# Queries of the first token group in the key-value stage of a linear-attention kernel

## The chip, the cores and the metric

The kernel runs on one core of a Trainium2 chip. The metric is the device time of one execution in microseconds (us). Engines: PE is TensorE, DVE VectorE, ACT ScalarE, POOL GpSimd, SP SyncE (here it only starts DMA transfers). PEld is PE's weight load.

## The reference

3125 tokens of 256 values pass a graph convolution, four transformer layers with linear attention (8 heads of 32), and a top-1 mixture of 8 experts. The change lies in the four layers:

```python
def _linear_attn(x, Wq, Wk, Wv, Wo, bo):
    split = lambda t: t.reshape(b, n, HEADS, DH).transpose(0, 2, 1, 3)
    q = softmax(split(x @ Wq) * scale, axis=-1)     # over the 32 values of a head
    k = softmax(split(x @ Wk) * scale, axis=-2)     # over all tokens
    v = split(x @ Wv)
    context = einsum('bhnd,bhne->bhde', k, v)
    out = einsum('bhnd,bhde->bhne', q, context)
    return out.transpose(0, 2, 1, 3).reshape(b, n, dm) @ Wo + bo

for i in range(DEPTH):
    x = x + _linear_attn(layernorm(x), ...)
    x = x + gelu(layernorm(x) @ W1 + b1) @ W2 + b2
x = x + gnn(xn) + mix(xn)
x = x + moe(layernorm(x))
```

The context sums over all tokens, so no token's attention can start before the keys and values of all 25 tiles are in.

## The kernel before

Tokens lie in 25 tiles of 125 (T), which form 5 groups of 5 tiles (G, TG). Each float32 factor is split in two float16 halves, high (H, written by ACT) and low (L, the rest, written by DVE), and `three` issues three products per block: high by high, high by low, low by high.

Each engine has its own program, written out by hand; semaphores join them. A layer has these stages:

- **Key-value stage**, `keys(l)`, which for layers 1 to 3 ends the pass of the layer before. For each tile, `kv` multiplies with the key and value weights into a PSUM bank (PA, two of them in turn). ACT takes the exponential of the keys (EF) and the high half of the values (VH), DVE writes the halves of the exponentials (EH, EL) and the low half of the values (VL), and `context` adds their product to PC. EF, EH and EL lie in the memory of QS, where the queries stand in the other stages. Beside the first 13 tiles (PEEL), `split` turns this layer's other weights into halves. The other 12 tiles are a hardware loop of four tiles (PER). The stage of layer 0 (`first`) also normalises X, sends the node table for the gathers to DRAM (`normal`, `table`, `table_low`) and copies X transposed (`own`).
- **Middle**, `mid(l)` and the start of `layer(l)`. The context is closed, divided by the key sums (RS, CN), transposed, split (CTH, CTL) and multiplied with the output weights (CWH, CWL). The query chain of group 0 stands beside it and behind it: product `q` into PH (two banks), `q_max` on DVE (maximum and difference into QS), `q_exp` on ACT for all five tiles at once, `q_norm` on DVE (sum, reciprocal, product), `q_t` on PE (transposes into PT, two banks), `q_hi` on ACT and `q_low` on DVE (halves into QTB). Then `attn` on PE and `x1` on DVE (residual and LayerNorm of group 0).
- **Start of the body**: query products and `q_max` of group 1, in turn with the transposes of the LayerNorm's output (`z2_t`, `z2_hi`, `z2_low`), in the order of START.
- **Body**, once for each group: 16 feed-forward units, whose products PE writes to PH and whose Gelu ACT computes twice (once for either half), with the graph gathers' products, the next group's query chain and attention among them; then the second feed-forward product `y`. Groups 1 and 2 are a hardware loop; the layers 0 to 2 are one too, with the next layer's key-value stage at its end.

`biases(l, part)` are small products of the next layer's biases. Lines of the rows: L1600 `three`, L1626 `biases`, L1699 `context`, L1705 the closing products of the context, L1712 its transposes, L1726 `q`, L1736 `q_t`, L1747 `attn`, L1757 `z2_t`; on DVE L1056, L1058 and L1060 EH, EL and VL, L1082 CWL, L1090 and L1092 `q_max`, L1100 to L1102 `q_norm`, L1107 `q_low`, L965 LayerNorm output; on ACT L723 the keys' exponential, L732 CWH, L736 `q_exp`, L745 `z2_hi`.

PE's side of the middle:

```python
def mid(l):
    for h in range(KD):
        ins = pe.matmul(PC[h][:, 0:129], ZR[:, 0:128], ZR[:, 0:129], start=False, stop=True, ...)
    ins.then_inc(ctx_end, 1)
    q(0, l * G, 0)
    q(0, l * G, 1)
    pe.wait_ge(cn_done, (l + 1) * KD)
```

## Time and profile before

| | us |
|---|---|
| median of 3 runs | 1761.77 (1760.89 to 1761.95) |
| the profiled execution's own time | 1757.66 |
| its span, first to last instruction | 1755.7 |
| PE busy | 1470.9 (84%) |
| DVE busy | 1254.5 (71%) |
| ACT busy | 769.7 (44%) |
| POOL busy | 672.7 (38%) |
| DMA, mean rate | 65 GB/s |

The time of an execution includes a little before and after its span. A row of the timeline reads: start, duration, engine, line, operation, tile written <- tiles read, shape; x2 means that two like instructions are joined; in brackets stands how long the engine had been idle and what ended that. "issue" is a wait for which the profile shows no releaser.

### The profile page before, as it was taken

To read this page: it belongs to the slowest core of one execution; us is meant where nothing else is said; L and a number is where in the kernel's file an instruction comes from. 1 tells how busy PE (TensorE), PEld (TensorE's weight loads), DVE (VectorE), ACT (ScalarE), POOL (GpSimd) and SP (SyncE) were. 2 spreads that over 40 slices of the span, in tenths; PEclk is the share of its full clock that TensorE was granted. 3 is DMA by queue.
4 is the path that set the end of the run, shared out by engine and by line. 5 is a ranking of instruction groups with operands and counts; after the bars stand their busy time and mean duration, and the time that the engine had idled before them with its cause. 6 is when DMAs were issued, how large, how long until landed. Compare 5 with 4: busy or idle time off the path is not lost.

```text
span 1755.7 us, 36164 instructions
## 1 busy us (share of the span) xinstructions
PE 1470.9 (84%) x11885; PEld 1185.8 (68%) x11885; DVE 1254.5 (71%) x3806; ACT 769.7 (44%) x1706; POOL 672.7 (38%) x816
## 2 busy tenths in 40 slices
PE   4876789899897998997879899887999897569996
PEld 3654567787666776785658787655888776547774
DVE  7468778787576787865678787667777749857774
ACT  6555345344341445542344444342544432237763
POOL 2000344345500444552004445500455531439987
PEclk9999889999897999998989999998999997579998
DMA  5002411112210121221102212300122422464541
GB/s 131 1 25 83 136 53 57 44 57 61 85 49 2 46 58 49 61 62 55 50 4 58 62 54 61 91 10 1 49 61 79 118 40 60 121 163 122 154 110 27
DMA packets 70819, 114.62 MB, mean 65 GB/s; under 512 B 20290, under 2 KB 50822, under 8 KB 70648
## 3 DMA queue, kind: packets, MB, share of 16 engines
q0 software_dynamic: 33936, 68.55, 14.2%
q1 hardware_dynamic: 36712, 43.97, 8.6%
q8 instruction: 86, 1.41, 0.3%
q14 instruction: 85, 0.70, 0.1%
HBM read 97.25 MB, written 17.78 MB: 66 GB/s over the span
## 4 chain that ended last, share of the span: by engine, by line
PE 53%; DVE 19%; issue 9%; ACT 7%; DVEq 1%; DMA 0%; POOL 0%; POOLq 0%; ACTq 0%; SPq 0%
PE PA L1600 24%; PE PH L1600 15%; PE PC L1878 3%; ACT HFB L759 2%; DVE HLB L1553 2%; PE PC L1699 1%; DVE ZN L965 1%; PE PT L1736 1%; DVE HLB L1140 1%; PE PT L1670 1%; PE PT L1757 1%; ACT HHB L756 1%; ACT HFB L898 1%; PE PA L1747 1%; PE PA L1660 1%
## 5 line engine op out<-in xcount | busy, mean ns | idle before, releaser
L623 POOL DMA_INDIRECT GB<-node_table,IB x400 | 394.9, 987 | 91.3 <-issue 73.9
L1600 PE MATMUL PH<-Z2B,W1H 128*128 128x250 f16 (+2 forms) x1536 | 348.7, 315 | 31.2 <-DVE Z2B L1131 17.4
L621 POOL TENSOR_TENSOR PPAD<-PPAD 128x1 f32<-128x1 f32 x200 | 47.5, 237 | 677.3 <-PE PC L1878 667.2
L1600 PE MATMUL PA<-W2H,HHB 128*125 128x256 f16 (+1 forms) x928 | 253.4, 273 | 1.0
L1600 PE MATMUL PA<-W2H,HLB 128*125 128x256 f16 (+1 forms) x928 | 252.9, 273 | 0.0
L1600 PE MATMUL PA<-W2L,HHB 128*125 128x256 f16 (+1 forms) x928 | 252.9, 273 | 0.0
L1600 PE MATMUL PH<-Z2B,W1L 128*128 128x375 f16 (+2 forms) x768 | 241.4, 314 | 0.0
L1600 PEld LDWEIGHTS PH<-Z2B,W1H 128*128 128x128 f16 x1536 | 141.7, 99 | 120.4 <-ACT HFB L759 32.9
L756 ACT ACTIVATE HHB<-PH,B1C 128x375 f16<-128x375 f32 (+1 forms) x320 | 167.7, 524 | 76.1 <-PE PH L1600 75.0
L745 ACT ACTIVATE Z2B<-PT 128x250 f16<-128x250 f32 x100 | 34.5, 379 | 374.9 <-PE PT L1757 374.6
L1140 DVE TENSOR_TENSOR HLB<-HFB,HHB 128x375 f16<-128x375 f32 (+1 forms) x320 | 151.0, 480 | 25.6 <-ACT HFB L759 25.3
L759 ACT ACTIVATE HFB<-PH,B1C 128x375 f32<-128x375 f32 (+1 forms) x320 | 166.1, 519 | 0.1
L1600 PE MATMUL PA<-KVH,ZB 128*125 128x512 f16 x400 | 140.5, 393 | 1.1 <-issue 1.1
L1600 PEld LDWEIGHTS PA<-W2H,HHB 128*125 128x125 f16 (+1 forms) x928 | 126.6, 136 | 3.9 <-DVE HLB L1553 2.5
L1600 PEld LDWEIGHTS PA<-W2L,HHB 128*125 128x125 f16 (+1 forms) x928 | 126.5, 136 | 0.3
L1600 PEld LDWEIGHTS PA<-W2H,HLB 128*125 128x125 f16 (+1 forms) x928 | 126.5, 136 | 0.0
L1146 DVE SCALAR_TENSOR_TENSOR X<-PA,X 125x256 f32<-125x256 f32 (+1 forms) x100 | 41.9, 419 | 99.4 <-PE PA L1600 99.4
L1600 PEld LDWEIGHTS PH<-Z2B,W1L 128*128 128x128 f16 x768 | 75.8, 99 | 39.7 <-issue 3.7
L1878 PE MATMUL PC<-OH,GB 128*128 128x96 f16 x1600 | 101.0, 206 | 1.7 <-DVE RF L994 1.7
L1670 PE MATMUL PT<-ID,ZN 125*128 125x125 f32 x200 | 48.6, 351 | 58.4 <-DVE ZN L965 41.8
L1878 PEld LDWEIGHTS PC<-OH,GB 128*128 128x128 f16 x1600 | 90.2, 98 | 7.4 <-issue 2.5
L1600 PE MATMUL PH<-QOH,ZB 128*125 128x256 f16 x400 | 91.1, 297 | 0.0
(309 smaller groups left out, 3462.2 us busy)
## 6 DMA issues: line engine op xcount, KB each, us to landing
AB<-in_L_ffn_w SPq DMA_DIRECT2D x8, 1024.0 KB, 10.3
ZB<-in_L_ffn_w SPq DMA_DIRECT2D x8, 1024.0 KB, 8.9
GB<-node_table,IB POOLq DMA_INDIRECT x400
SW<-in_L_mix_W SPq DMA_DIRECT2D x4, 1024.0 KB, 8.2
HHB<-in_L_mix_W SPq DMA_DIRECT2D x4, 1024.0 KB, 6.1
dispatched<-OH POOLq DMA_DIRECT2D x16, 249.9 KB, 5.9
QTB<-dispatched SPq DMA_DIRECT2D x8, 451.5 KB
X<-in_x SPq DMA_DIRECT2D x5, 560.0 KB
```

The costliest lines, as they stand in the source:

```text
L621: pool.tensor_tensor(PPAD[:, 2 + q:3 + q], PPAD[:, 0:1], PPAD[:, 1:2], ALU.add)
L623: pool.indirect_dma_start(out=GB[:, s, i, :], out_offset=None, in_=TAB, in_offset=bass.IndirectOffsetOnAxis(ap=IB[:, 2 * q + i:2 * q + i + ...
L745: act.activation(Z2H[:, :, j * P:(j + 1) * P], halves(PT[j % 2][:, 0:2 * P]), ACT.Copy).then_inc(t2_hi, 1)
L756: act.activation(HH[:, f, t0 * P:(t0 + tn) * P], PH[u % 2][:, 0:tn * P], ACT.Gelu, scale=1.0 / WS, bias=B1C[:, f:f + 1]).then_inc(hh_done, 1)
L759: act.activation(HF[:, u % RING, 0:tn * P], PH[u % 2][:, 0:tn * P], ACT.Gelu, scale=1.0 / WS, bias=B1C[:, f:f + 1]).then_inc(gelu_done, 1)
L898: act.activation(HE[:, f % 3, :], PH[f % 2][:, 0:CP], ACT.Relu, scale=1.0 / WS, bias=EB1[:, ds(e * NF + f, 1)]).then_inc(er_done, 1)
L1140: dve.tensor_tensor(HL[:, f, cols], HF[:, u % RING, 0:tn * P], HH[:, f, cols], ALU.subtract).then_inc(hl_done, 1)
L1146: dve.scalar_tensor_tensor(tile(g, j), PA[(j + 1) % 2][0:P, 0:D], 1.0 / WS, tile(g, j), ALU.mult, ALU.add).then_inc(x2_done, 1)
L1553: dve.tensor_tensor(HL[:, f, 0:CP], HE[:, f % 3, :], HH[:, f, 0:CP], ALU.subtract).then_inc(ehl_done, 1)
L1600: ins = pe.matmul(o, st(a, c), mv(b, c), start=(start and n == 0), stop=(stop and n == 3 * k - 1), **kw)
L1670: ins = pe.transpose(PT[j % 2][:, h * P:(h + 1) * P], ZN[:, j, h * 128:(h + 1) * 128], ID[0:P, 0:P])
L1878: ins = pe.matmul(PC[q // 2 % 2][:, h * W:(h + 1) * W], GB[:, s, i, c:c + 128], OH[:, 2 * q + i, :], start=(h + q % 2 + i + part == 0), st ...
```

## The change

The queries of group 0 move into the key-value stage of their layer, at fixed tiles: product and `q_max` at tiles 6, 8, 10, 12 and 14 (KQ_AT), `q_exp` behind tile 15 (KX_AT), `q_norm` at 17 to 21 (KN_AT), transposes and high halves at 19 to 23 (KT_AT), low halves at 20 to 24 (KL_AT). In layer 0 transposes and halves come after the loop, as QTB holds other data until then. In the middle, products and `q_max` of group 1 take the places of group 0's: three in the middle, two after attention; bias parts 0 to 3 are spread anew; the transposes of the LayerNorm output stand together. EF, EH and EL move from QS to HFB, whose Gelu results are read by then. The hardware loops of four tiles are written out, with all 25 tiles in straight order. No operation is added or taken away.

```diff
--- before.py
+++ after.py
@@ -64,7 +63,14 @@
     TAB_AT = 2
-    START = ((0, 1), (2, 3), (4,))
+    KQ_AT = range(6, 16, 2)
+    KX_AT = 15
+    KN_AT = range(17, 17 + TG)
+    KT_AT = range(19, 19 + TG)
+    KL_AT = range(20, 20 + TG)
@@ -175,9 +181,6 @@
-        EF = QS[:, 0:2, :]
-        EH = QS[:, 2, :].bitcast(f16).rearrange("p (b d) -> p b d", b=2)
-        EL = QS[:, 3, :].bitcast(f16).rearrange("p (b d) -> p b d", b=2)
         QR = sb("QR", [P, TG * HEADS], f32)
@@ -188,6 +191,8 @@
         HF = HFB[:, :].rearrange("p (b n) -> p b n", b=RING)
+        EF = HFB[0:P, 0:2 * D].rearrange("p (b d) -> p b d", b=2)
+        EH, EL = [HFB[0:P, (2 + n) * D:(3 + n) * D].bitcast(f16).rearrange("p (b d) -> p b d", b=2) for n in range(2)]
         HE = HFB[:, 0:3 * CP].rearrange("p (b n) -> p b n", b=3)
@@ -816,25 +821,28 @@
                 own(t - TAB_AT - 3)
+                if t == KX_AT:
+                    q_exp(0)
             for t in range(T - TAB_AT, T):
...
                 own(t)
+            for j in range(TG):
+                q_hi(0, j)
...
                 head(l)
-                for t in range(PEEL):
+                for t in range(T):
                     kv(l, t, t % 2)
-                    split(l, t)
-                with act.Fori(0, (T - PEEL) // PER) as r:
-                    for i in range(PER):
-                        kv(l, r * PER + PEEL + i, (PEEL + i) % 2)
+                    if t < PEEL:
+                        split(l, t)
+                    if t == KX_AT:
+                        q_exp(l * G)
+                    if t in KT_AT:
+                        q_hi(l * G, t - KT_AT[0])
...
                 mid(l)
-                q_exp(l * G)
-                for j in range(TG):
-                    q_hi(l * G, j)
                 for j in range(TG):
@@ -1071,16 +1079,14 @@
                 ch.end()
-                q_max(l * G, 0)
-                q_max(l * G, 1)
+                q_max(l * G + 1, 0)
                 dve.wait_ge(ct_hi, l + 1)
                 dve.tensor_tensor(CTL[:, :, :], halves(PT[0][:, 0:D]), CTH[:, :, :], ALU.subtract).then_inc(ct_lo, 1)
-                q_max(l * G, 2)
-                q_max(l * G, 3)
+                q_max(l * G + 1, 1)
                 for h in range(KD):
...
                     dve.tensor_tensor(CWL[:, h, :], PA[h][:, 0:D], CWH[:, h, :], ALU.subtract).then_inc(cw_lo, 1)
-                q_max(l * G, TG - 1)
+                q_max(l * G + 1, 2)
@@ -1358,6 +1364,10 @@
                     split(0, t)
+                if t in KQ_AT:
+                    q_max(0, KQ_AT.index(t))
+                if t in KN_AT:
+                    q_norm(0, KN_AT.index(t))
                 if t == TAB_AT - 1:
@@ -1370,30 +1380,31 @@
             dve.wait_ge(agg_init, T)
+            for j in range(TG):
+                q_low(0, j)
...
                 dve.tensor_copy(B1C[:, :], B1N[:, :])
-                for t in range(PEEL):
+                for t in range(T):
                     kv(l, t, t % 2)
-                    split(l, t)
-                with dve.Fori(0, (T - PEEL) // PER) as r:
-                    for i in range(PER):
-                        kv(l, r * PER + PEEL + i, (PEEL + i) % 2)
+                    if t < PEEL:
+                        split(l, t)
+                    if t in KQ_AT:
+                        q_max(l * G, KQ_AT.index(t))
+                    if t in KN_AT:
+                        q_norm(l * G, KN_AT.index(t))
+                    if t in KL_AT:
+                        q_low(l * G, KL_AT.index(t))
...
                 mid(l)
+                x1(0, l * G)
+                q_max(l * G + 1, 3)
+                q_max(l * G + 1, 4)
                 for j in range(TG):
-                    q_norm(l * G, j)
-                for j in range(TG):
-                    q_low(l * G, j)
-                x1(0, l * G)
-                for pair in START:
-                    for j in pair:
-                        q_max(l * G + 1, j)
-                    for j in pair:
-                        z2_low(l * G, j)
+                    z2_low(l * G, j)
                 for i in QN_AHEAD:
@@ -1700,19 +1711,21 @@
-            def mid(l):
+            def mid(l, final):
                 for h in range(KD):
...
                 ins.then_inc(ctx_end, 1)
-                q(0, l * G, 0)
-                q(0, l * G, 1)
+                q(1, l * G + 1, 0)
+                q(1, l * G + 1, 1)
+                pe.wait_ge(tq_lo, (l + 1) * G * TG - (G - 1) * TG)
                 pe.wait_ge(cn_done, (l + 1) * KD)
...
                 ins.then_inc(ct_mm, 1)
-                q(0, l * G, 2)
-                q(0, l * G, 3)
+                q(1, l * G + 1, 2)
+                if not final:
+                    biases(l + 1, 0)
                 pe.wait_ge(ct_lo, l + 1)
@@ -1923,46 +1936,42 @@
                 head(l)
-                for t in range(T if first else PEEL):
+                for t in range(T):
                     kv(l, t, t % 2)
...
                         bias_out(l)
+                    if t in KQ_AT:
+                        if t == KQ_AT[0]:
+                            pe.wait_ge(rows_done, l + 1)
+                            pe.wait_ge(wlo_done, l * WLO + KD)
+                        q(0, l * G, KQ_AT.index(t))
                     if first:
                         own(t - TAB_AT - 3)
+                    elif t in KT_AT:
+                        q_t(l * G, KT_AT.index(t))
                 if first:
...
                     pe.wait_ge(agg_init, T)
-                else:
-                    with pe.Fori(0, (T - PEEL) // PER) as r:
-                        for i in range(PER):
-                            t = r * PER + PEEL + i
-                            kv(l, t, (PEEL + i) % 2)
-                            context(l, t - 1, (PEEL + i - 1) % 2)
+                    for j in range(TG):
+                        q_t(l * G, j)
                 context(l, T - 1, (T - 1) % 2)
...
             def layer(l, final=False):
-                pe.wait_ge(rows_done, l + 1)
-                mid(l)
-                q(0, l * G, TG - 1)
+                mid(l, final)
                 if not final:
-                    biases(l + 1, 0)
                     biases(l + 1, 1)
-                for j in range(TG):
-                    if j == 2 and not final:
-                        biases(l + 1, 2)
-                    q_t(l * G, j)
                 pe.wait_ge(cw_lo, (l + 1) * KD)
                 attn(l * G)
+                for j in range(3, TG):
+                    q(1, l * G + 1, j)
                 if not final:
+                    biases(l + 1, 2)
                     biases(l + 1, 3)
-                for tiles in START:
-                    for j in tiles:
-                        q(1, l * G + 1, j)
-                    for j in tiles:
-                        z2_t(l * G, j)
+                for j in range(TG):
+                    z2_t(l * G, j)
                 pe.wait_ge(wlo_done, (l + 1) * WLO)
...
                 with pe.Fori(1, G - 2) as g:
```

The order on PE, in the pass of layers 0 to 2, behind the products that make PA from the context (CTH, CTL); before, from the end of the last query product of group 0:

```order
L1600 MATMUL PH<-QOL,ZB 125x256
L1600 MATMUL PH<-QOH,ZB 125x256
L1621 ISA
L1622 REGISTER_ALU
L1626 MATMUL PC<-VEC,SW 128x1 x8
L1736 MATMUL PT<-ID,QS 128x125 x4
L1626 MATMUL PC<-VEC,SW 128x1 x4
L1736 MATMUL PT<-ID,QS 128x125 x2
L1732 REGISTER_ALU
L1736 MATMUL PT<-ID,QS 128x125 x2
L1732 REGISTER_ALU
L1736 MATMUL PT<-ID,QS 128x125 x2
```

And now, from the third query product on:

```order
L1632 ISA
L1633 REGISTER_ALU
L1637 MATMUL PC<-VEC,SW 128x1 x4
L1611 MATMUL PA<-QOH,CTH 128x256
L1611 MATMUL PA<-QOL,CTH 128x256
L1611 MATMUL PA<-QOH,CTL 128x256
L1611 MATMUL PA<-QOH,CTH 128x256
L1611 MATMUL PA<-QOL,CTH 128x256
L1611 MATMUL PA<-QOH,CTL 128x256
L1637 MATMUL PC<-VEC,SW 128x1 x4
L1756 ISA
L1760 MATMUL PA<-RB,ONE 125x256
```

The transposes of the five query tiles and the bias parts that stood ahead of attention (first row L1747, now L1760) are gone from there; bias part 0 stands ahead of the context's products, part 1 behind them, and attention is next.

The order on DVE in the key-value stage of layers 1 to 3 (EH, EL, VL of each tile). Before, from the start of the loop of four tiles:

```order
L1381 UNCONDITIONAL_BRANCH
L1381 ISA
L1056 TENSOR_SCALAR QS<-QS 125x256
L1058 SCALAR_TENSOR_TENSOR QS<-QS 125x256
L1060 SCALAR_TENSOR_TENSOR VL<-PA,VH 125x2x128
L1054 ISA
L1056 TENSOR_SCALAR QS<-QS 125x256
L1058 SCALAR_TENSOR_TENSOR QS<-QS 125x256
L1060 SCALAR_TENSOR_TENSOR VL<-PA,VH 125x2x128
L1054 ISA
```

And now, at tile 21:

```order
L1062 REGISTER_ALU
L1064 TENSOR_SCALAR HFB<-HFB 125x256
L1066 SCALAR_TENSOR_TENSOR HFB<-HFB 125x256
L1068 SCALAR_TENSOR_TENSOR VL<-PA,VH 125x2x128
L1106 TENSOR_REDUCE QR<-QS 125x8
L446 ISA
L1107 RECIPROCAL QR<-QR 125x8
L446 REGISTER_ALU
L1108 TENSOR_TENSOR QS<-QS,QR 125x256
L1113 SCALAR_TENSOR_TENSOR QTB<-PT,QTB 128x2x125
L1062 REGISTER_ALU
```

Behind the three instructions of the tile stand a `q_norm` of three and a `q_low`.

## Rows read from the trace of the kernel before

**Rows 1.** Windows by stage: us, busy us of each engine (x instructions), granted clock, DMA share, GB/s

```profile
478.00:530.90 52.90, 48.69 (x331) 31.43 (x329) 35.30 (x92) 23.26 (x59) 0.00 (x0) 0.97 0.12 41
490.00:505.00 15.00, 12.97 (x94) 8.52 (x92) 13.42 (x32) 7.53 (x17) 0.00 (x0) 1.00 0.01 2
530.90:571.30 40.40, 28.34 (x168) 26.61 (x168) 26.54 (x90) 6.69 (x15) 0.00 (x0) 0.70 0.01 2
118.00:201.00 83.00, 57.81 (x437) 37.41 (x436) 63.00 (x178) 39.14 (x108) 9.81 (x16) 0.98 0.24 74
201.00:237.20 36.20, 27.45 (x171) 25.20 (x169) 26.68 (x90) 6.71 (x15) 19.27 (x33) 0.72 0.50 158
```

**Rows 2.** Timeline, PE, layer 1's key-value stage: start us, us, instruction, [idle before <-releaser]

```profile
496.67 0.22 PE L1699 MATMUL PC<-VH,QS 125*128 125x129 f16 x1
...
507.57 0.22 PE L1699 MATMUL PC<-VH,QS 125*128 125x129 f16 x1
...
530.30 0.22 PE L1699 MATMUL PC<-VH,QS 125*128 125x129 f16 x1 [1.25 <-DVE VL L1060]
```

**Rows 3.** Timeline, DVE, key-value stages of layers 0 and 1

```profile
158.83 0.40 DVE L1056 TENSOR_SCALAR QS<-QS 125x256 f16<-125x256 f32 x1 [0.72 <-ACT QS L723]
...
519.75 0.29 DVE L1056 TENSOR_SCALAR QS<-QS 125x256 f16<-125x256 f32 x1 [0.77 <-ACT QS L723]
```

**Rows 4.** Timeline, PE, layer 1's middle, from the last context product to the body

```profile
533.89 0.40 PE L1705 MATMUL PC<-ZR 128*128 128x129 f16 x2 [3.09 <-issue]
...
544.78 0.43 PE L1736 MATMUL PT<-ID,QS 125*128 125x125 f32 x2 [1.80 <-DVE QS L1102]
...
551.41 0.42 PE L1747 MATMUL PA<-RB,ONE 128*125 128x256 f16 x1
...
557.49 0.95 PE L1626 MATMUL PC<-VEC,SW 128*128 128x1 f32 x8
...
558.30 0.30 PE L1726 MATMUL PH<-RB,ONE 128*125 128x256 f16 x1
...
559.10 0.27 PE L1726 MATMUL PH<-RB,ONE 128*125 128x256 f16 x1
...
562.20 0.79 PE L1757 MATMUL PT<-ID,ZN 125*128 125x125 f32 x4 [2.17 <-DVE ZN L965]
...
571.30 0.49 PE L1600 MATMUL PH<-Z2B,W1H 128*128 128x375 f16 x2 [1.28 <-DVE Z2B L1131]
```

**Rows 5.** Timeline, DVE, layer 1's middle: query maxima, normalisations, low halves; LayerNorm output

```profile
539.95 0.41 DVE L1090 TENSOR_REDUCE QM<-PH 125x8 f32<-125x256 f32 x1
...
540.74 0.74 DVE L1082 TENSOR_TENSOR CWL<-PA,CWH 128x256 f16<-128x256 f32 x2
...
544.64 0.41 DVE L1100 TENSOR_REDUCE QR<-QS 125x8 f32<-125x256 f32 x1
...
545.67 0.41 DVE L1100 TENSOR_REDUCE QR<-QS 125x8 f32<-125x256 f32 x1
...
550.40 0.84 DVE L1107 SCALAR_TENSOR_TENSOR QTB<-PT,QTB 128x250 f16<-128x250 f32 x2 [0.92 <-ACT QTB L740]
...
552.07 0.42 DVE L1107 SCALAR_TENSOR_TENSOR QTB<-PT,QTB 128x250 f16<-128x250 f32 x1 [0.83 <-ACT QTB L740]
...
561.73 1.38 DVE L965 TENSOR_SCALAR ZN<-X,MV,NT 125x256 f32<-125x256 f32 x4
```

**Rows 6.** Timeline, middles of layers 0 and 3: DVE, ACT, and PE just after attention

```profile
207.28 0.74 DVE L1082 TENSOR_TENSOR CWL<-PA,CWH 128x256 f16<-128x256 f32 x2
...
223.51 0.95 PE L1626 MATMUL PC<-VEC,SW 128*128 128x1 f32 x8
...
1203.74 0.71 ACT L732 ACTIVATE CWH<-PA 128x256 f16<-128x256 f32 x2 [1.72 <-PE PA L1600]
...
1220.33 0.27 PE L1726 MATMUL PH<-RB,ONE 128*125 128x256 f16 x1
```

**Rows 7.** Timeline, ACT, layer 1, ahead of the body

```profile
570.75 1.27 ACT L736 ACTIVATE QS<-QS 125x1280 f32<-125x1280 f32 x1 [0.32 <-DVE QS L1092]
```

More of the change, by code:

```diff
@@ L39, in build @@
     PEEL = 13
-    PER = 4
     WLO = 3 + 2 * 4
@@ L85, in build @@
     CLEAN_AT = 3
-    assert len(QN_AHEAD) + len(QN_AT) == TG and T * P == N and G * TG == T and (T - PEEL) % PER == 0 and EI * L * G == EW and CP <= 512
+    assert len(QN_AHEAD) + len(QN_AT) == TG and T * P == N and G * TG == T and EI * L * G == EW and CP <= 512
     ctx = ExitStack()
```

## The prediction

> **What bounds the kernel now.** I began with the windows, one for each stage, since an average over the span mixes stages of different kinds. In the key-value stage of layer 1 TensorE (PE) is busy 48.7 of 52.9 us at clock 0.97. In the middle that follows, from the last key-value product to the first feed-forward product, it is busy 28.3 of 40.4 us, and at clock 0.70; VectorE (DVE) is busy 26.5 us and ScalarE 6.7. No engine fills the middle: it is a chain handed from engine to engine. Layer 0 shows the same, 57.8 of 83.0 us and then 27.5 of 36.2 [rows 1].
>
> Next, the timeline of PE inside the middle. After a gap of 3.09 us, put down to issue, come the closing product of the context and the query products. The transposes of the softmaxed queries start at 544.78, after a wait for the normalisation on DVE, and attention starts only at 551.41 and ends at 557.49 [rows 4]. What attention needs besides queries, the low half of the context's weights (CWL), is finished at 540.74 + 0.74 = 541.48 [rows 5]. So about 10 us of the middle are query softmax and transposes alone. That is the length at stake.
>
> Then the key-value stage, which is to hold this work. PE's step for one tile is (507.57 - 496.67) / 6 = 1.82 us where weights are split beside it, and (530.30 - 507.57) / 12 = 1.89 us after that, in the loop of four tiles [rows 2]. DVE is full in the first part (13.4 of 15.0 us [rows 1]), and spare by 0.77 us a tile in the second [rows 3]. There is room, but less than the work to be placed.
>
> **What the middle gains.** Query softmax, transposes and halves go. Of the rest the order stays, except that the fourth query product gives way to a bias part of nearly the same length: a query product takes 559.10 - 558.30 = 0.80 us, the x8 bias part up to 0.95 [rows 4]. So CWL is ready 0.15 later and attention can start at 541.6 in place of 551.41, 9.8 us earlier. Attention itself took 557.49 - 551.41 = 6.1 us, as PE came to it after waits and was at its half clock; now it follows an unbroken run of products, and I take five at full clock, 5 x 0.77 = 3.8, which gives 2.3 more. Together **12.1 us** in layers 1 and 2.
>
> In layer 3 no bias part is there, and one query product less stands ahead of the context's weights. CWH was written by 1203.74 + 0.71 = 1204.45; CWL ends half of a pair's 0.74 later, 0.35, less the product of 0.77: 1204.1. With 3.8 for attention its end is 1207.9 in place of 1220.33 [rows 6]: **12.4 us**. In layer 0 CWL ends at 208.02; the end at full clock would be 212.0 in place of 223.51, 11.5; the transposes now just ahead leave the engine cooler, and I take **11.0**.
>
> After attention comes LayerNorm, which stays as it is (557.49 to 562.20, 4.7 us). Then, before, two query products stood between the transposes of tiles 1 and 2, and again between 3 and 4, with maxima and differences on DVE; the exponential of group 1 started 570.75 - 562.20 = 8.55 us after the first transpose [rows 4, 7]. Now all five query products are done. DVE still writes the remaining four tiles of the LayerNorm (4 x 0.34 from 1.70 for five) and two pairs of maxima and differences (540.74 - 539.95 = 0.79 each), 2.9 us; then two exchanges over two PSUM buffers, each 552.07 - 550.40 = 1.67 by the like exchange of the queries [rows 5], and 0.3 to the exponential: 6.5. That is **2.1 us** for every layer.
>
> Against that stands the clock at the start of the body. The query products which kept PE busy there are gone, so I expect the first two or three units cold. A fast unit is 6 x 0.16 = 0.96 us from the 0.49 of two [rows 4], a cold one twice that. The first two units are behind ScalarE's exponential and table load in any case; I charge 0.6 us in layers 0 to 2, whose fourth unit waits for bias work on DVE anyway, and 1.0 in layer 3.
>
> Sum: 2 x (12.1 + 2.1 - 0.6) + (12.4 + 2.1 - 1.0) + (11.0 + 2.1 - 0.6) = 27.2 + 13.5 + 12.5 = **53.2 us**.
>
> **What the key-value stages pay (layers 1 to 3).** Five query products of 0.77 to 0.80 on PE, and as many maxima and differences of 0.79 on DVE, at tiles 6 to 14. Both engines are full there, each can work beside the other, so the larger counts once: 5 x 0.8 = 4.0. The exponential (1.27 us [rows 7]) stands on ScalarE at tile 15 ahead of the exponential of keys of tile 16; it waits for nothing new, and 0.4 remains after the slack. Normalisations, 545.67 - 544.64 = 1.03 us each [rows 5], at tiles 17 to 21 against 0.77 spare [rows 3]: 0.25 over at tiles 17 and 18. From tile 19 PE has a transpose pair of 0.43 [rows 4] as well, at tiles 20 and 21 DVE a low half of 0.35 besides: 0.43, 0.6, 0.6, and then 0.43 for each of tiles 22 and 23. Sum 3.0. The loop of four is written out, and a tile falls from 1.89 to 1.82: 12 x 0.07 = 0.9 back. That makes 4.0 + 0.4 + 3.0 - 0.9 = **6.5 us a layer**, 19.5 for three.
>
> The new waits are cheap where they stand: PE's wait for rows and low weights at tile 6 has the key-value products of tile 7 behind it, but both were finished at tile 4; its wait for the last low half ahead of the context's transposes comes 3 us after that half is issued. The jump back of the outer loop stays, with its 3.09 [rows 4]. No DMA is moved on SP or POOL. The node table of layer 0 is written later with its stage, and the first gathers with it, but the body that uses them from its sixth unit on is no earlier than before.
>
> **What layer 0 pays.** Here DVE and ScalarE form a ring: DVE normalises X, ScalarE writes a table row and a copy and only then the next exponential, for which DVE waits 0.72 us [rows 3]. The new DVE work is placed ahead of that normalisation, so it counts in full: 5 x 0.79 + 5 x 1.03 = 9.1. The exponential on ScalarE is in the ring too, 1.1. The transposes come after the loop, because the copies in QTB are read until then: five tiles over two buffers, 2 x 1.67 and a pair of 0.43, 3.8 us, on the path. **14.0 us**: layer 0 gives back more than its middle gains.
>
> **Sum.** 53.2 - 19.5 - 14.0 = 19.7 us less. The profiled execution took 1757.66 us (span 1755.7), which becomes 1738.0; it lies 4 us under the median of 1761.77, which becomes **1742 us**.
>
> **Rivals.**
> *Better hidden.* Only PE's own work counts in layers 1 to 3, 5 x 0.77 + 5 x 0.43 = 6.0, and 1.7 us of PE's waits there go: 4.3 a layer. In layer 0 the tail costs 2.2, and no body starts cold. 53.2 + 2.8 - 12.9 - 12.4 = 30.7, **1731 us**. For it speaks that DVE has 17.6 us idle in the stage [rows 1]; against it that the idle time lies after tile 13.
>
> *Cold body.* Every body pays the full reheating that attention pays before the change, 6.1 - 3.8 = 2.3 us, in place of my 2.8 for all four: 6.4 more, **1748 us**; with the 2.1 of the exchanges lost too, 1757. Rows show PE slow after its waits and fast after a run. The Trainium skill's page "TensorE: Matmul & The Clock Gate", section "HAM oscillation — how this bites in real kernels", says that an engine which pauses between bursts is taken back to its half clock and starts each next burst there. By that rule, work taken out of the short gaps ahead of the body is work that kept it warm, and the sum would be 13.3 in place of 19.7; the 0.70 of the middle agrees that such gaps cost clock, and what the new gaps do no row shows.
>
> *Strung out, and slower.* The stage is a handshake over two buffers: products, exponential, halves, context. If each new piece stands in that ring as it does in layer 0, PE's and DVE's share add instead of overlapping: 5 x (0.77 + 0.79) + 1.27 + 5 x 1.03 + 5 x (0.43 + 0.38 + 0.35) - 0.9 = 19.1 a layer, and 17.9 in layer 0: 75.2 against 53.2, **1784 us**. It turns to a loss from 13.1 us a layer on. PE's 4 us of waits in 53 speak against it.
>
> *It cancels.* The stages cost about 13 us each, or attention stays cold and the exchanges gain nothing beside a cost of 9: about **1761 us**.
>
> **Chances.** Forecast 0.54, better hidden 0.12, cold body 0.20, cancels 0.06, strung out 0.08. The bounds of the stage's cost are 4.3 and 19.1; I take 6.5, by the spare time in the rows. The range, 1730 to 1757, takes in the first three cases. A difference under 0.2%, 3.5 us, can't be told from none: faster 0.88, the same 0.05, slower 0.07.
>
> **What would show it.** In the profile after: layer 1's stage from the first product to the last context product about 59 us, layer 0's about 97 with the query transposes at its end; in layer 1 attention starting 7.7 us after the closing context product (551.41 - 533.89 = 17.5 before) and lasting 3.8, and the body 23 us after that product (571.30 - 533.89 = 37.4 before). It is wrong if the stages grow by 13 us, if attention runs at half clock (1.5 us a tile), or if PE waits for DVE at tiles 17 to 21 by more than 0.6 a tile.

## The result, and the profile after

| | before | after |
|---|---|---|
| median, us | 1761.86 (1760.89 to 1762.20, 4 runs) | 1737.82 (1733.53 to 1738.88, 4 runs) |
| the profiled execution's own time | 1757.66 | 1736.9 |
| its span | 1755.7 | 1735.2 |
| PE busy | 1470.9 (84%) | 1458.6 (84%) |
| DVE busy | 1254.5 (71%) | 1250.5 (72%) |

The ratio is 0.9863, 95% interval 0.9846 to 0.9879: 24.0 us less by the medians, 20.8 by the two profiled executions. The forecast was 1742 (19.7 less), within 1730 to 1757.

First the windows of after: key-value stage and middle of layer 1, then of layer 0; columns as in [rows 1].

```profile
480.39:538.00 57.61, 53.40 (x374) 36.50 (x373) 45.16 (x122) 26.14 (x65) 0.00 (x0) 0.97 0.12 38
541.43:566.20 24.77, 18.95 (x130) 16.19 (x131) 17.65 (x66) 5.75 (x11) 0.00 (x0) 0.79 0.01 1
120.48:215.34 94.86, 66.15 (x477) 44.70 (x475) 71.72 (x199) 42.23 (x114) 13.79 (x24) 0.92 0.24 74
215.34:239.20 23.86, 17.92 (x131) 15.48 (x130) 17.66 (x65) 5.38 (x10) 14.17 (x24) 0.79 0.57 187
```

The stage of layer 1 grew from 52.8 to 57.9 us (first product to last context product; forecast about 59), that of layer 0 from 80.7 to 95.1 (forecast about 97, counted from 118.00, which is 2.6 us ahead of its first product). The middles are short, but their clock is still only 0.79. In layer 1 it is granted at half in two places: 3.4 us just behind the closing product, after the gap at the outer loop's jump back, and 10.2 us from 559.2 on, among the transposes ahead of the body and past its first units.

Now PE in layer 1's middle, to be laid beside [rows 4].

```profile
541.43 0.27 PE L1716 MATMUL PC<-ZR 128*128 128x129 f16 x2 [3.15 <-issue]
...
548.36 0.32 PE L1760 MATMUL PA<-RB,ONE 128*125 128x256 f16 x1 [0.23 <-DVE CWL L1088]
...
552.18 0.27 PE L1611 MATMUL PA<-CWH,QTB 128*125 128x256 f16 x1
...
557.00 0.76 PE L1770 MATMUL PT<-ID,ZN 125*128 125x125 f32 x4 [1.34 <-DVE ZN L973]
560.29 1.06 PE L1770 MATMUL PT<-ID,ZN 125*128 125x125 f32 x4 [2.53 <-DVE Z2B L1137]
561.95 0.65 PE L1770 MATMUL PT<-ID,ZN 125*128 125x125 f32 x2 [0.60 <-DVE Z2B L1137]
563.73 0.81 PE L1611 MATMUL PH<-Z2B,W1H 128*128 128x375 f16 x2 [1.13 <-DVE Z2B L1137]
```

Attention starts 6.93 us after the closing product (forecast 7.7; before 17.5). What releases it is CWL, as the prediction said, no longer the queries. It lasts 4.1 us at full clock (forecast 3.8; before 6.1). The body starts 22.3 us after the closing product (forecast 23; before 37.4). Read alike, with starts of PE's rows, for all layers (us, before to after):

| layer | stage | closing product to attention | attention | z2_t to first unit | closing product to first unit |
|---|---|---|---|---|---|
| 0 | 80.7 to 95.1 | 16.9 to 6.5 | 5.7 to 4.1 | 8.8 to 6.8 | 36.1 to 22.0 |
| 1 | 52.8 to 57.9 | 17.5 to 6.9 | 6.2 to 4.1 | 9.1 to 6.7 | 37.4 to 22.3 |
| 2 | 53.3 to 58.3 | 16.6 to 7.5 | 5.6 to 4.1 | 8.8 to 6.7 | 35.6 to 22.9 |
| 3 | 52.9 to 58.3 | 15.3 to 4.7 | 5.6 to 4.1 | 8.8 to 6.7 | 34.3 to 20.1 |

So the ledger of the two profiled executions is: middles 56.1 less, stages of layers 1 to 3 15.5 more, layer 0's stage 14.4 more. That would be 26.2 less; the spans differ by 20.5. The bodies hold the rest: from first unit to the next stage, layers 0 to 2 went from 240.8, 242.7 and 240.7 to 243.1, 243.5 and 243.5 us, 5.9 more, though the change touches only their start.

Cut at the first unit of each group, the body shows where. In layer 0 (the pieces run from the first unit of a group to its `y`, and from there to the next group) groups 0, 1 and 2 took 26.7, 26.2 and **30.7** us to their `y` before, and 26.9, 26.4 and **32.5** after. The third group follows the jump back of the hardware loop over groups 1 and 2. DVE at that place, before:

```profile
332.82 0.36 DVE L1230 TENSOR_TENSOR AB<-PC,AB 128x192 f32 x1 [0.32 <-issue]
336.66 0.06 DVE L951 MEMSET PAD<- 125x1 f32 x1 [3.48 <-issue]
```

and after:

```profile
333.34 0.36 DVE L1236 TENSOR_TENSOR AB<-PC,AB 128x192 f32 x1 [0.35 <-issue]
338.21 0.06 DVE L959 MEMSET PAD<- 125x1 f32 x1 [4.51 <-issue]
```

DVE stands still 3.48 us at its jump back, and 4.51 after the change; in layers 1 and 2 it is 3.40 and 3.51, then 4.58 and 4.58. PE waits for the LayerNorm output that comes out of it, 5.77 us:

```profile
342.30 0.68 PE L1681 MATMUL PT<-ID,ZN 125*128 125x125 f32 x2 [5.77 <-DVE ZN L973]
```

In the profile of before the same wait is 4.99 us. I had not priced it.

The stage itself, PE in layer 1 of after: context products at the first query tile, then tiles 21 and 22, then the last one.

```profile
497.07 0.22 PE L1710 MATMUL PC<-VH,HFB 125*128 125x129 f16 x1 [1.36 <-DVE VL L1068]
...
499.58 0.22 PE L1710 MATMUL PC<-VH,HFB 125*128 125x129 f16 x1
...
529.96 0.41 PE L1749 MATMUL PT<-ID,QS 125*128 125x125 f32 x2 [0.85 <-DVE QTB L1113]
...
532.31 0.40 PE L1749 MATMUL PT<-ID,QS 125*128 125x125 f32 x2 [0.19 <-DVE QTB L1113]
...
537.78 0.22 PE L1710 MATMUL PC<-VH,HFB 125*128 125x129 f16 x1 [1.34 <-DVE VL L1068]
```

A tile with a query product takes 499.58 - 497.07 = 2.51 us. Without one, tiles take 1.85 and 1.75 in turn, and it is the tiles of 1.75 that got the products (experiment 1 has the loop written out and no queries in it): 0.76 for each of the five. Tiles 15 and 16, where the exponential stands, take 1.85 and 1.75: it costs nothing. The tiles with a normalisation take 2.02, 0.2 to 0.3 over. The third pair of transposes waits 0.85 us, the fourth 0.19, the others not at all: PT has two banks, and the bank comes free when DVE has taken the first low half, which stands behind the fourth normalisation. That step is 2.99 us.

### The profile page after: what moved, and what is told of

Its sections match the earlier page's. It is cut to its first block, busy times and chain, and to the rows that moved or that the text cites. A ratio compares the mean times of both kernels' runs of the same rounds, so it can differ in the third digit from the quotient of the medians.

```text
span 1735.2 us, 35967 instructions
## 1 busy us (share of the span) xinstructions
PE 1458.6 (84%) x11885; PEld 1171.4 (68%) x11885; DVE 1250.5 (72%) x3806; ACT 768.8 (44%) x1706; POOL 672.7 (39%) x816
## 3 DMA queue, kind: packets, MB, share of 16 engines
q0 software_dynamic: 33936, 68.55, 14.4%
## 4 chain that ended last, share of the span: by engine, by line
PE 54%; DVE 18%; issue 9%; ACT 6%; DVEq 1%; DMA 0%; POOL 0%; POOLq 0%; ACTq 0%; SPq 0%
PE PA L1611 25%; PE PH L1611 16%; PE PC L1891 3%; ACT HFB L764 2%; DVE HLB L1564 2%; PE PC L1710 1%; DVE ZN L973 1%; PE PT L1770 1%; DVE HLB L1146 1%; PE PT L1749 1%; PE PT L1681 1%; ACT HHB L761 1%; ACT HFB L906 1%; PE PA L1760 1%; PE PA L1671 1%
## 5 line engine op out<-in xcount | busy, mean ns | idle before, releaser
L1611 PE MATMUL PH<-Z2B,W1H 128*128 128x250 f16 (+2 forms) x1536 | 355.5, 320 | 26.3 <-DVE Z2B L1137 16.6
L1611 PE MATMUL PH<-Z2B,W1L 128*128 128x375 f16 (+2 forms) x768 | 245.3, 319 | 0.0
L750 ACT ACTIVATE Z2B<-PT 128x250 f16<-128x250 f32 x100 | 34.3, 379 | 367.3 <-PE PT L1770 367.1
L717 ACT ACTIVATE ZB<-PT 128x250 f16<-128x250 f32 (+1 forms) x100 | 38.2, 383 | 116.6 <-PE PT L1681 115.5
```

Of the source, the lines that this page charges most:

```text
L717: act.activation(Z1H[:, :, ds((g * TG + j) * P, P)], halves(PT[j % 2][:, 0:2 * P]), ACT.Copy).then_inc(t1_hi, 1)
L750: act.activation(Z2H[:, :, j * P:(j + 1) * P], halves(PT[j % 2][:, 0:2 * P]), ACT.Copy).then_inc(t2_hi, 1)
L1611: ins = pe.matmul(o, st(a, c), mv(b, c), start=(start and n == 0), stop=(stop and n == 3 * k - 1), **kw)
```

## Experiments

The kernel before was run beside each set of experiments, with medians of 1761.3, 1761.8 and 1763.0 us; ratios are to it. "After" is 1737.8.

**1. The loops of four alone.** Of the kernel before, only the hardware loops in the key-value stages are written out; the cut shows PE, and DVE and ACT have the like.

```diff
-                    with pe.Fori(0, (T - PEEL) // PER) as r:
...
+                    for t in range(PEEL, T):
+                        kv(l, t, t % 2)
+                        context(l, t - 1, (t - 1) % 2)
```

> The kernel before with the loops of four tiles in the key-value stages of layers 1 to 3 written out on PE, DVE and ACT, and nothing else. My theory: the loops cost 0.07 us a tile, so each of the three stages is 0.9 us shorter (52.8 to 51.9) and the time falls by 2 to 3 us; DVE's wait at the jump back of the group loop (3.5 us before, 4.5 us in the changed kernel) stays near one of these. Rival, the whole stage is better hidden because of straight code: each stage falls by 2 us or more, and the time by over 6.

1758.5 us, ratio 0.9977 (0.9959 to 0.9995). The stages of layers 1 to 3 fell to 51.7, 52.3 and 51.8 us, 1.1 each: the term of 0.9 in the prediction is right. The queries' own cost in a stage is therefore 5.2 + 1.1 = 6.3 us. Context products at the place of the first query product, here without queries, 499.08 - 497.33 = 1.75 us, and at the next tile:

```profile
497.33 0.22 PE L1697 MATMUL PC<-VH,QS 125*128 125x129 f16 x1 [1.71 <-DVE VL L1059]
...
499.08 0.22 PE L1697 MATMUL PC<-VH,QS 125*128 125x129 f16 x1
...
500.93 0.22 PE L1697 MATMUL PC<-VH,QS 125*128 125x129 f16 x1
```

**2. Group 0 alone.** Of the change, the part on group 1 is undone: its products and maxima stand among the transposes behind attention again, and nothing fills the middle but bias products.

```diff
-                q(1, l * G + 1, 0)
-                q(1, l * G + 1, 1)
                 pe.wait_ge(tq_lo, (l + 1) * G * TG - (G - 1) * TG)
...
```

> The changed kernel with only group 0's queries moved: group 1's query products and maxima stand behind attention as before the change. My theory: the move of group 0 is worth most of the gain; attention comes after as few us as in the changed kernel (5 to 7 after the closing product), but partly at half clock (5 to 6 us in place of 4.1), and the stretch from the LayerNorm output to the body takes 8.8 us again in place of 6.7: 2.5 to 4 us a layer, the time 9 to 15 us above the changed kernel's. Rival, the products of group 1 only delay the context's chain: attention starts 1.5 us or more earlier a layer and the time is within 4 us of the changed kernel's.

1743.7 us, ratio 0.9896 (0.9861 to 0.9932), 5.9 us over after: between the theory and its rival. PE at the start of layer 1's attention:

```profile
547.33 1.71 PE L1636 MATMUL PC<-VEC,SW 128*128 128x1 f32 x8
548.90 0.45 PE L1756 MATMUL PA<-RB,ONE 128*125 128x256 f16 x1
...
552.99 0.27 PE L1610 MATMUL PA<-CWL,QTB 128*125 128x256 f16 x1
```

A product of attention records 0.42 us until 552.99, then 0.27: more than half of the attention runs at 1.2 GHz, and it takes 6.0 us (5.8 to 6.9 in the four layers, 4.1 in after). That was predicted: the query products in the middle keep PE at 2.4 GHz. What I had wrong was the exchange: from `z2_t` to the first unit it is 7.1 us in layers 0 to 2, not the 8.8 of before, and 9.2 in layer 3. The programs of those layers differ there by the last bias parts, which stand together just ahead of the transposes in layers 0 to 2. With them PE is granted its full clock through the whole exchange, without them 0.63 on average; that the bias products are what keeps the clock up is read from this one difference. The middles cost 1.7, 1.5, 1.3 and 5.9 us, 10.4 together, and the bodies give back 4.7. So filling the middle is worth 6 us, most of it in layer 3, and moving group 0 the other 18. The first units of every body run at full clock here, with the query products back among the transposes.

**3. Sixty-four instructions ahead of the loop.** To see whether the wait at DVE's jump depends on where the loop lies, 64 memsets of one element are put where DVE waits for constants anyway, at the start of the program.

```diff
             ch0 = Chain(dve, d_head, 0, LN + 1)
+            for i in range(64):
+                dve.memset(ZN2[:, 0, i:i + 1], 0.0)
             dve.wait_ge(const_done, 1)
```

> The changed kernel with 64 one-element memsets more on DVE near the start, in a stretch where it waits for constants. They change nothing but where DVE's later instructions lie. My theory: DVE's wait of 4.5 us at the jump back of the group loop (3.5 before the change) is a fetch of instructions and depends on where the jump's target lies; it changes by 1 us or more either way, and the third group of layers 0 to 2 with it (32.6 us against 30.7). Rival, the wait is the loop's own (its length, or a wait for another engine): it stays at 4.5 and the time is the changed kernel's within 3 us.

1719.0 us, ratio 0.9754 (0.9719 to 0.9789): 18.8 us less than after, for work added. DVE at the same place:

```profile
335.45 0.36 DVE L1236 TENSOR_TENSOR AB<-PC,AB 128x192 f32 x1 [0.35 <-issue]
336.07 0.06 DVE L959 MEMSET PAD<- 125x1 f32 x1 [0.26 <-issue]
```

and PE, which waited 5.77 us:

```profile
340.16 0.43 PE L1683 MATMUL PT<-ID,ZN 125*128 125x125 f32 x2 [1.52 <-DVE ZN L973]
```

The third groups take 26.4, 26.3 and 26.3 us in place of 32.5, 32.6 and 32.6: 18.7 in all, the whole difference. That is more than the wait of 4.5 each, since PE loses its clock as well. The window of that group in layer 0 of after

```profile
333.14:365.60 32.46, 25.55 (x200) 18.95 (x201) 23.66 (x78) 17.88 (x43) 13.22 (x19) 0.89 0.17 50
```

and of this kernel

```profile
335.25:361.60 26.35, 23.24 (x200) 17.67 (x201) 23.56 (x78) 17.94 (x43) 12.94 (x19) 1.00 0.20 60
```

show the same 200 products with PE busy 25.6 us at clock 0.89, and 23.2 at 1.00. The queue for instructions, 14, moved fewer packets, 71 in place of 87. The DMA views of the first wait alone, 333.70 to 338.21 in after and 333.18 to 336.66 in before, have

```profile
q14 instruction: 2, 0.02, 1.7%
```

and

```profile
q14 instruction: 1, 0.01, 0.6%
```

In after the two packets lie at 335.12 to 336.35, in before the one at 334.62 to 334.93. This holds in every run of this document: each of the 27 jumps back of this loop that wait 3.4 to 4.6 us has such packets inside the wait, one where it is 3.4 to 3.5 us and two where it is 4.2 to 4.6, and DVE goes on 1.7 to 1.9 us after the last one. None of the 15 jumps that take 0.2 to 0.3 us has any. So the wait goes with a fetch of instructions, and the 1 us that it is longer after the change goes with the second packet, of 0.92 us.

**4. The same in the kernel before.**

> The kernel before with the same 64 memsets near DVE's start. My theory: in the kernel before, too, DVE's wait at the jump back of the group loop (3.5 us) is a fetch and goes with another placement; the third group of layers 0 to 2 falls from 30.7 to about 26.2 us and the time by 12 to 15 us, to about 1748; the change proper, placement apart, is then worth 1748 - 1719 = 29 us and not 24. Rival, only the changed kernel has an avoidable wait: before stays within 4 us of 1761, and most of the 43 us of the padded changed kernel belong to the change.

1745.8 us, ratio 0.9897 (0.9855 to 0.9939), 16.0 us less; the third group takes 26.2, and the packets of that queue go from 85 to 71. With the placement evened out, the change is worth 1745.8 - 1719.0 = 26.8 us, not 24.0. The difference of 2.8 is less than the scatter of these medians. The pieces of the profiles point the same way and are larger: the third groups are 1.8, 1.3 and 1.8 us longer in after than in before, 4.9 together.

**5. A hundred and twenty-eight.** The same with 128 memsets, in a single execution.

> The changed kernel with 128 memsets, not 64. If DVE's wait at the jump back is a fetch that depends on where the loop lies, it is back, at some 3 to 5 us, or still gone, but not a matter of the number of memsets before it; if the memsets help in another way, such as by warming or delaying DVE, 128 are no worse than 64 and the third group stays at 26.4 us. The memsets themselves cost up to 4 us here, as they last longer than the wait that they fill.

1718.5 us; the jump waits nowhere, the third group takes 26.2 us, 72 packets. So three placements don't wait: 64 ahead of either kernel, 128 ahead of after. Two do, those of before and after, whose loops begin 11 recorded DVE instructions apart. The Trainium skill, page "Runtime: NRT & Kernel Launch", section "Instruction fetch mechanics", says that instructions are prefetched in sequence in blocks of 256, two of which an engine other than PE holds, and that a taken branch to a block which it doesn't hold waits for a DMA fetch. The trace agrees, by the packets inside each wait. It has 298 DVE records from one jump of this loop to the next, 19 of them semaphore events. By that page, as an estimate, a body of this length fits two blocks from most starts and touches three from an unlucky one. Layer 3's loop, of 219 records, shows no such wait in any run. Where the blocks begin no trace shows, so the account of good and bad placements is argued.

**6. Layer 0's ring.** In layer 0 `q_max` and `q_norm` stand behind the normalisation of X and the low halves of the table, not ahead of them.

```diff
-                if t in KQ_AT:
-                    q_max(0, KQ_AT.index(t))
-                if t in KN_AT:
-                    q_norm(0, KN_AT.index(t))
                 if t == TAB_AT - 1:
...
                 table_low(t - TAB_AT - 1)
+                if t in KQ_AT:
+                    q_max(0, KQ_AT.index(t))
+                if t in KN_AT:
+                    q_norm(0, KN_AT.index(t))
```

> The changed kernel; in layer 0's key-value stage query maxima and normalisations stand behind the normalisation of X and the low half of the table row, not ahead of them. My theory of the ring (new DVE work ahead of the normalisation counts in full, behind it the first 0.72 us of each is hidden): the stage shrinks from 95.1 to about 90 us, 0.8 us at each of tiles 6, 8, 10, 12, 20 and 21, and the time falls by 4 to 5 us against the changed kernel. Rival, DVE is simply full in that stage: 95 us as before.

1731.9 us, ratio 0.9828 (0.9793 to 0.9863), 5.9 less than after; the stage falls from 95.07 to 90.09. DVE in after, at a tile with a normalisation, ends by waiting for the exponential of the next:

```profile
194.57 0.42 DVE L1108 TENSOR_TENSOR QS<-QS,QR 125x256 f32<-125x256 f32 x1
194.91 0.41 DVE L1319 TENSOR_SCALAR X<-X,CN,QTB 125x256 f32<-125x256 f32 x1
195.23 0.47 DVE L1326 SCALAR_TENSOR_TENSOR HLB<-X,DT,HLB 125x256 f16<-125x256 f32 x1
196.43 0.29 DVE L1064 TENSOR_SCALAR HFB<-HFB 125x256 f16<-125x256 f32 x1 [0.72 <-ACT HFB L728]
```

and in this kernel doesn't:

```profile
193.67 0.41 DVE L1106 TENSOR_REDUCE QR<-QS 125x8 f32<-125x256 f32 x1
194.11 0.20 DVE L1107 RECIPROCAL QR<-QR 125x8 f32<-125x8 f32 x1
194.35 0.43 DVE L1108 TENSOR_TENSOR QS<-QS,QR 125x256 f32<-125x256 f32 x1
194.69 0.29 DVE L1064 TENSOR_SCALAR HFB<-HFB 125x256 f16<-125x256 f32 x1
```

The 0.72 stood between X and the next exponential on ScalarE; queries' work in that place costs nothing up to that length. So the ring of layer 0 was there, and about half of what it charged was a matter of order.

**7. The LayerNorm halves first.** Behind the LayerNorm, DVE takes `z2_low` of tiles 0 and 1 before the last maxima.

```diff
                 x1(0, l * G)
-                q_max(l * G + 1, 3)
-                q_max(l * G + 1, 4)
                 for j in range(TG):
                     z2_low(l * G, j)
+                    if j in (1, 3):
+                        q_max(l * G + 1, 3 + j // 2)
```

> The changed kernel; ahead of the body DVE writes the low halves of tiles 0 and 1 first and takes the last two query maxima between the pairs of low halves, not ahead of all five. My theory: the two maxima (0.79 us each) stand on the chain ahead of the first low half and can be done while DVE waits for ScalarE and PE in the exchange; from the first transpose to the first unit 5.1 us in place of 6.7, the time 5 to 7 us below the changed kernel's. Rival, the exponential of the queries, which waits for the last maxima, and the table load behind it set the start: the first unit comes earlier but the first group of the body grows by as much, and the time stays within 2 us.

1729.6 us, ratio 0.9812 (0.9775 to 0.9848), 8.2 less than after. DVE in layer 1:

```profile
558.26 0.74 DVE L1137 TENSOR_TENSOR Z2B<-PT,Z2B 128x250 f16<-128x250 f32 x2
558.92 0.42 DVE L1096 TENSOR_REDUCE QM<-PH 125x8 f32<-125x256 f32 x1
559.37 0.42 DVE L1098 TENSOR_TENSOR QS<-PH,QM 125x256 f32<-125x256 f32 x1
```

In after the two low halves came 1.5 us later, behind two maxima and differences, and PE's second batch of transposes waited 2.53 us for them. From `z2_t` to the first unit it is now 5.15 us in every layer (6.73), 4 x 1.6 = 6.4 us (the whole was expected to be 5 to 7), and the first group of layers 1 and 2 takes 26.3 in place of 27.2. The exchange is what bounds this stretch, as the prediction held; its order could be better.

**8. Keeping PE warm.** Products of zeros (16, 34 and 8 of them, not part of the computation) fill PE's gaps ahead of the transposes' batches and the body.

```diff
+                warm(16)
                 for j in range(TG):
                     z2_t(l * G, j)
+                    if j in (1, 3):
+                        warm((34, 0, 8)[j - 1])
```

> The changed kernel with products of zeros (128x128) on PE, written to a part of PC that is free: 16 ahead of the LayerNorm output's transposes, 34 after the second, 8 after the fourth, to keep PE busy in the gaps ahead of the body. My theory of the cold start: the transposes of tiles 2 to 4 and the first units run at full clock; the first group of the body falls by 0.5 to 1.2 us and the exchange by 0.5, the time by 3 to 6 us. Rival, the clock there is behind ScalarE's exponential and table load: the units are faster and nothing else moves, the time is within 2 us.

1735.5 us, ratio 0.9846 (0.9810 to 0.9883), 2.3 less than after (3 to 6 were expected), which the scatter of both hides. The pieces are clearer: `z2_t` to first unit 6.24 in layers 0 to 2 (6.7 to 6.8), but 7.14 in layer 3 (6.72); the first group 26.2 in layers 1 and 2 (27.2) and 22.0 in layer 3 (23.5), but 27.5 in layer 0 (26.9). The first units show what happened. In after the first two and all or part of the third are at half clock in every layer; here none is in layers 2 and 3 and two in layer 1, while in layer 0 the first three are fast and the fourth is slow. The longer cold start thus costs about 1 us in layers 1 and 2 and 1.5 in layer 3. Two cold units cost next to nothing: layers 1 and 2 take the same 26.2 here.

**9. Parts 3, 6 and 7 together.**

> The changed kernel with the 64 memsets, layer 0's query work behind the table row, and the low halves ahead of the last two maxima. My theory: the three parts stand in different places and add up: 19 for the placement, 5 for layer 0's ring, 6 for the order ahead of the body, about 1708 us. Rival, they share a cause (a start of the body that comes earlier waits for something else): 1713 or more.

1706.8 us, ratio 0.9687 (0.9651 to 0.9723). The three gains add up: 1737.8 - 18.8 - 5.9 - 8.2 = 1704.9.

**10. And warm, with 16, 12 and 8 products.**

> The kernel of e8_all with products of zeros on PE in the gaps ahead of the body (16, 12 and 8 of 128x128). My theory of the cold start: as in e6_warm the first group of layers 1 and 2 falls by 0.5 to 1 us and that of layer 3 by 1.5, 2 to 4 us less than e8_all's 1706.8. Rival: with the shorter exchange the first units wait for ScalarE's exponential and table load at either clock, and the time stays at 1706.8 within 2 us.

1703.6 us (1702.7 to 1703.9), ratio 0.9662 (0.9646 to 0.9678): 59.5 us under the kernel before beside it, and the lowest median. That it is faster than part 9 isn't shown: the fastest executions of the two took 1702.7 and 1702.8 us. In the profile the exchange falls from 5.15 to 4.7 or 4.8 us, and the first group of layer 3 from 23.5 to 22.3. In layers 1 and 2, where 0.5 to 1 us was expected, it goes from 26.3 to 26.5, with two cold units in both kernels.

**11. Is DVE full at tiles 17 to 21?** A copy of 0.35 us (its result is not used) is added on DVE at each of these tiles of layers 1 to 3.

```diff
+                    if t in (17, 18, 19, 20, 21):
+                        dve.tensor_copy(ZN2[:, 0, :], X[:, 0, :])
```

> The changed kernel with one more DVE copy of 125x256 (about 0.35 us) at each of tiles 17 to 21 of the key-value stages of layers 1 to 3. My theory: DVE sets the step there, 0.25 to 0.6 us over PE's; the stage grows by 5 x 0.35 = 1.7 us or a little less, from 58.0 to about 59.6.

One execution: 1739.7 us. The stages are 58.8, 58.9 and 59.0, 0.6 to 0.9 more, not 1.7. DVE's timeline says why:

```profile
527.72 0.42 DVE L1108 TENSOR_TENSOR QS<-QS,QR 125x256 f32<-125x256 f32 x1
528.06 0.29 DVE L1401 COPY ZN<-X 125x256 f32<-125x256 f32 x1
528.26 0.29 DVE L1064 TENSOR_SCALAR HFB<-HFB 125x256 f16<-125x256 f32 x1
```

The copy takes 528.26 - 528.06 = 0.20 us of DVE's time, not 0.35. Tiles 18 to 20 go from 2.02 to 2.22, by exactly that: DVE sets the step there, as forecast, and it has no idle time between these rows. The step with the waiting transposes stays at 2.99, the one behind it goes from 2.35 to 2.55.

**12. The same copy where DVE should have room,** at tiles 14, 15, 16, 23 and 24.

> The changed kernel with the same copy at tiles 14, 15, 16, 23 and 24 in its stead. My theory: DVE has 0.4 to 0.8 us spare there; the stage grows by 0.5 us at most (to 58.5). Rival, every piece of DVE work stands in the ring of the stage: 1.7 us in this kernel as in the other.

One execution: 1737.8 us, with stages of 57.9, 58.3 and 58.3, exactly those of after. Work on DVE that stands where it is spare is free: the stages of layers 1 to 3 are no ring that every piece lengthens, and the rival "strung out" falls for them.

## Why the prediction held, and where it did not

The forecast of the profiled execution was 1738.0 us and it took 1736.9. Several misses that nearly cancel stand behind that, so the 1.1 us between the two numbers is in part luck.

| term, us | forecast | measured |
|---|---|---|
| middles, closing product to first unit | -56.0 | -56.1 |
| start of the bodies (first group) | +2.8 | +1.3 |
| stages of layers 1 to 3 | +19.5 | +15.5 |
| stage of layer 0 | +14.0 | +14.4 |
| third groups (DVE's jump back) | 0 | +4.9 |
| elsewhere, by difference | 0 | -0.8 |
| profiled execution | -19.7 | -20.8 |

**Attention earlier.** Right in cause, as row 548.36 shows: CWL releases it. In layer 1 it starts 0.8 us sooner than forecast. The order on DVE is not why: CTL starts as soon as ScalarE has written CTH, at 538.12 before and at 545.01 after. The first two rows are of before, the third of after:

```profile
537.74 0.38 ACT L729 ACTIVATE CTH<-PT 128x256 f16<-128x256 f32 x1 [8.43 <-PE PT L1712]
538.16 0.42 DVE L1077 TENSOR_TENSOR CTL<-PT,CTH 128x256 f16<-128x256 f32 x1
545.05 0.42 DVE L1084 TENSOR_TENSOR CTL<-PT,CTH 128x256 f16<-128x256 f32 x1 [1.45 <-ACT CTH L734]
```

What differs is PE's clock, which I had taken as unchanged there. Between the closing product and the context's products it is at half clock for 5.0 us before, and for 3.4 us after. Where the half clock lasts 4.6 us, in layer 2 of after, attention starts 7.5 us behind the closing product, and in layer 3, where the clock is full throughout and no bias part stands ahead, 4.7. By layer the middles gain 14.1, 15.1, 12.7 and 14.2 us against a forecast of 13.1, 14.2, 14.2 and 14.5: that the sums agree to 0.1 is luck. The full clock of attention (4.1 us in every layer) came as forecast, and experiment 2 shows that the query products in the middle give it.

**Exchange ahead of the body.** Forecast 2.1 us a layer, measured 2.4, 2.1 and 2.1 in layers 1 to 3 and 2.0 in layer 0.

**Cold body.** The rival at 1748 needed 9 us; the first groups changed by +0.2, -0.7, +0.7 and +1.1 us. The mechanism came as forecast: before, the first units run at full clock in all four layers, and after, the first two and all or part of the third run at half clock in all four. The windows of the first 3.7 us of the body, layer 1 before, layer 1 after, layer 1 of experiment 2:

```profile
571.30:575.00 3.70, 2.65 (x16) 1.48 (x17) 2.81 (x7) 3.67 (x6) 0.00 (x0) 1.00 0.01 2
563.73:567.43 3.70, 3.70 (x12) 1.78 (x13) 3.09 (x8) 2.76 (x4) 0.00 (x0) 0.50 0.00 0
566.54:570.24 3.70, 2.66 (x16) 1.48 (x17) 2.81 (x7) 3.67 (x6) 0.00 (x0) 1.00 0.00 0
```

The cost was near the forecast too, 0.2, 0.7 and 1.1 us in layers 0, 2 and 3 (forecast 0.6, 0.6 and 1.0). Layer 1 gained instead, because the kernel before fell to half clock later in that group, from 576.4 to 583.3, and took 27.9 us for it. The Trainium skill's page "TensorE: Matmul & The Clock Gate", section "HAM oscillation — how this bites in real kernels", on which the rival drew, has an engine lose its clock when it pauses between bursts; the trace agrees, in the 0.42 us of experiment 2, in the 0.89 of the third group and in the 0.50 above, behind waits of 1.34, 2.53, 0.60 and 1.13 us. What the rival had wrong is the price: two cold units cost next to nothing and a third about 1 us, not 2.3 (experiment 8).

**Stages of layers 1 to 3.** Tile by tile against experiment 1: the query products cost 5 x 0.76 = 3.8, forecast 4.0, and the tile ahead of the first became 0.36 shorter; the exponential 0, not 0.4; the written-out loops gave 1.1 back, not 0.9; normalisations, transposes and low halves come to 2.7, forecast 3.0, but for another reason. I had spread them over five tiles, with a pair of transposes adding its recorded 0.43. In the run of PE's products a pair adds 0.22 from start to start (524.92 to 525.14), and a normalisation adds 0.2 where DVE is full (experiment 11); over a third of the cost, 2.99 - 1.85 = 1.1 us, is the single step of 2.99, where transposes wait for a bank that a late low half holds. "Better hidden", with 4.3 a layer, was nearer to the measured 5.2 than the forecast's 6.5, but it had PE alone count, and at tiles 17 to 21 DVE sets the step.

**Layer 0.** The transposes after the loop, read from PE's timeline:

```profile
210.81 1.09 PE L1749 MATMUL PT<-ID,QS 125*128 125x125 f32 x4 [0.47 <-ACT AB L803]
212.58 1.07 PE L1749 MATMUL PT<-ID,QS 125*128 125x125 f32 x4 [0.68 <-DVE QTB L1113]
214.25 0.65 PE L1749 MATMUL PT<-ID,QS 125*128 125x125 f32 x2 [0.59 <-DVE QTB L1113]
214.69 0.32 PE L1710 MATMUL PC<-VH,HFB 125*128 125x129 f16 x1
```

214.69 - 210.81 = 3.9 us, forecast 3.8. The other 10.5 are the ring, forecast 10.2. Tile by tile against experiment 1, a step grows by 0.79 us for a query product and maximum, by 1.10 for the exponential and by 1.02 for a normalisation, the lengths that I had put on the ring; experiment 6 takes 5.0 of it away by the order alone.

**The step that failed.** The sum priced the bodies at their first units only. It took PE's jump of 3.09 us as constant, rightly (3.15 and 3.08 in after), and never asked about the other engines' jumps. DVE's was 3.5 us on the path, three times, and grew by 1.1 when the program ahead of it changed length. Experiments 3 and 4 show this term by removing it: 18.8 and 16.0 us. Without its growth the third groups would not have taken 4.9 us more, and the profiled execution would have been about 6 us under the forecast.

**The median.** I put it 4 us over the profiled execution, as before; after, it lies 0.9 over. That is most of the distance from 1742 to 1737.8. The kernel before spread from 1757.7 to 1767.7 over its runs beside the experiments, so the 4 us were this spread and not a property of the kernel.

**Open.** Why a placement needs one packet, two or none at DVE's jump; what fills the 1.7 to 1.9 us between the last packet and DVE's next instruction; why the tile ahead of the first query product is 0.36 us shorter; and where 0.8 us elsewhere went.

## What to carry to other kernels

Work in a chain that no engine fills can move into a stage that one engine fills, and costs there less than its own length where the other engines have room; where several engines form a ring, put the moved work behind what the next engine waits for, not ahead of it. Read each engine's wait at every jump back of a hardware loop before and after any edit, since instructions added or taken away anywhere ahead of the loop can change it by microseconds per pass. Work moved out of a gap was also what kept TensorE's clock up there, so it pays to fill the gap that remains with other useful work (6 us here).

## What the runs showed of the hardware

- A copy of 125x256 float32 on DVE records 0.29 us and takes 0.20 from start to start.
- DVE's jump back of a loop of 298 recorded instructions took 3.4 to 4.6 us in the placements of before and after and 0.2 to 0.3 us in three others, reached by 64 or 128 one-element memsets at the start; for three jumps the whole time changed by 16 to 19 us. One packet of the instruction queue lies in each wait of 3.4 to 3.5 us, two in each of 4.2 to 4.6, none in the short ones.
- PE's jump back of the outer loop took 3.1 to 3.7 us in nearly all kernels, 4.55 and 4.91 once each, and no edit here removed it.
- A pair of 125x125 float32 transposes records 0.38 us at full clock but delays the next product by only 0.22 when it stands in an unbroken run: durations of single records overstate what an inserted instruction costs.
- Eight one-column bias products took 0.95 us at full clock and 1.71 at half clock. With sixteen of them ahead of the transposes the exchange of experiment 2 took 7.1 us at a granted clock of 1.00, without them 9.2 at 0.63.
